# Two-bank chunks of products: all three passes into one bank, then all three into the other

### What is the reference?

```python
# x: (128, 128, 1024); subjects, adapter_idx: (128,)
def _L0(x, subjects, weights, bias):
    out = jnp.einsum('bct,bcd->bdt', x, weights[subjects])
    return out + bias[subjects][:, :, None]

def _L1(x, W, A, Bm, scalings, adapter_idx):
    H = jnp.einsum('btd,od->bto', x, W)                       # 1024 x 1024 weights
    xa = jnp.einsum('btd,brd->btr', x, A[adapter_idx])        # rank 16
    delta = jnp.einsum('btr,bor->bto', xa, Bm[adapter_idx])
    return H + delta * scalings[adapter_idx][:, None, None]

x = x + _L0(x, itok_B_0_7, L0_cond_weights, fside_8xS_0)
x = x + _L1(x, L1_cond_W, L1_cond_A, L1_cond_Bm, L1_cond_scalings, itok_B_0_6)
```

### What was edited?

The loop over the banks goes outside the loop over the passes. The matmuls, their operands and their number stay; only their order within a chunk of X or Z changes. Before it was left and right bank for each pass; after it is three passes into the left bank, then three into the right. The chunks of Y keep their order.

```diff
-                for n, (a, b) in enumerate(PASSES):
-                    if CHAIN[i] == Y:
-                        parts = [(Y_BANK, w_narrow[:, NARROWS[i], k, b, :])]
-                    elif NARROWS[i] is not None:
-                        parts = [(banks[:, h, 0:Q], w_narrow[:, NARROWS[i], k, b, Q * h:Q * (h + 1)]) for h in range(2)]
-                    else:
-                        moving = w_first[:, k, b, :] if i == 0 else w_wide[:, WIDES[i], k, b, :]
-                        left = Q + 2 * RANK if i == 0 else Q + RANK
-                        parts = [(banks[:, 0, 0:left], moving[:, 0:left]), (banks[:, 1, 0:Q], moving[:, left:left + Q])]
-                    for to, moving in parts:
+                for h in range(1 if CHAIN[i] == Y else 2):
+                    for n, (a, b) in enumerate(PASSES):
+                        if CHAIN[i] == Y:
+                            to, moving = Y_BANK, w_narrow[:, NARROWS[i], k, b, :]
+                        elif NARROWS[i] is not None:
+                            to, moving = banks[:, h, 0:Q], w_narrow[:, NARROWS[i], k, b, Q * h:Q * (h + 1)]
+                        else:
+                            row = w_first[:, k, b, :] if i == 0 else w_wide[:, WIDES[i], k, b, :]
+                            left = Q + 2 * RANK if i == 0 else Q + RANK
+                            to, moving = (banks[:, 0, 0:left], row[:, 0:left]) if h == 0 else (banks[:, 1, 0:Q], row[:, left:left + Q])
                         last = nc.tensor.matmul(to, xs[:, i, a, k, :], moving,
                                                 start=(FIRST[i] and k == 0 and n == 0), stop=(k == KC - 1 and n == 2), skip_group_check=True)
```

### What did one profiled run look like?

One profiled execution on the slowest core, in us unless ns is written; L12 is line 12 of the kernel. 1 busy time (PEld: TensorE's weight loads), 2 busy tenths in 40 slices (PEclk: granted clock), 3 DMA queues, 4 the chain that ended last, 5 costly groups with the idle time before them and its releaser, 6 DMA issues.

```text
span 1618.0 us, 36919 instructions
## 1 busy us (share of the span) xinstructions
PE 1574.9 (97%) x10678; PEld 1459.1 (90%) x10678; DVE 989.9 (61%) x1637; ACT 755.4 (47%) x1755; POOL 337.4 (21%) x535
## 2 busy tenths in 40 slices
PE   4599999999999999999999999999999999999998
PEld 4499999999999999999999999999999999999997
DVE  7665665665655656656656656656656656655663
ACT  4344444444444444444444444444444444444443
POOL 4221121121121121121221221221221221221220
PEclk9899999999999999999999999999999999999999
DMA  4233333333333333333333332333333333333331
GB/s 163 82 139 106 115 123 106 114 123 106 113 124 106 113 125 105 115 125 104 115 125 103 116 124 104 116 121 105 118 118 107 118 116 110 116 115 112 113 127 68
DMA packets 91782, 185.04 MB, mean 114 GB/s; under 512 B 16586, under 2 KB 49764, under 8 KB 91772
## 3 DMA queue, kind: packets, MB, share of 16 engines
q1 hardware_dynamic: 91772, 184.92, 33.9%
HBM read 116.07 MB, written 68.79 MB: 114 GB/s over the span
## 4 chain that ended last, share of the span: by engine, by line
PE 95%; DVE 2%; DMA 1%; issue 1%; ACT 0%; SPq 0%; POOL 0%; DVEq 0%; POOLq 0%
PE bank L809 79%; PE bank L848 11%; PE bank L850 4%; PE bank L841 2%; DVE w_narrow L608 1%; DVE raw_w L608 0%; DMA raw_w<-wt_dram 0%; DVE xs L608 0%; DVE w_wide L608 0%; DMA scratch_v<-b_now 0%; DVE s L611 0%; DVE s_raw L608 0%; DVE w_first L608 0%; PE bank L902 0%; DVE raw_ab L734 0%
## 5 line engine op out<-in xcount | busy, mean ns | idle before, releaser
L809 PEld LDWEIGHTS bank<-w_wide,xs 128*128 128x128 f32 x4608 | 599.5, 190 | 34.2 <-DVE xs L608 8.7
L809 PE MATMUL bank<-w_wide,xs 128*128 128x272 f32 (+1 forms) x4608 | 616.9, 286 | 12.6 <-DVE s L611 8.2
L809 PE MATMUL bank<-w_narrow,xs 128*128 128x512 f32 (+1 forms) x3072 | 569.4, 338 | 1.4 <-DVE w_narrow L608 1.4
L809 PEld LDWEIGHTS bank<-w_narrow,xs 128*128 128x128 f32 x3072 | 469.1, 190 | 62.3 <-issue 1.6
L809 PE MATMUL bank<-w_first,xs 128*128 128x288 f32 (+1 forms) x1536 | 217.4, 291 | 16.9 <-POOL w_wide L358 16.9
L848 PE MATMUL bank<-g,n_now 128*128 128x512 f32 x768 | 219.9, 394 | 0.2 <-DVE zt L608 0.2
L809 PEld LDWEIGHTS bank<-w_first,xs 128*128 128x128 f32 x1536 | 200.4, 190 | 16.9 <-issue 16.9
L608 DVE TENSOR_TENSOR xs<-x_raw,xs 128x512 fp32r<-128x512 f32 x256 | 193.1, 754 | 10.4 <-ACT xs L423 3.7
L367 POOL TENSOR_TENSOR n_raw<-n_raw,ident 128x128 f32<-128x128 f32 x128 | 92.4, 740 | 441.6 <-DMA n_raw<-w_dram 441.6
L608 DVE TENSOR_TENSOR xs<-s_raw,xs 128x512 fp32r<-128x512 f32 x192 | 140.3, 731 | 67.5 <-ACT xs L423 67.4
L423 ACT ACTIVATE o_sb<-bank 128x512 f32<-128x512 f32 x256 | 151.4, 592 | 58.6 <-PE bank L850 58.6
(11 more groups left out here) (72 smaller groups left out, 1086.6 us busy)
## 6 DMA issues: line engine op xcount, KB each, us to landing
x_raw<-xt_dram SPq DMA_DIRECT2D x128, 512.0 KB, 3.3
out_dram<-o_sb SPq DMA_DIRECT2D x128, 512.0 KB, 2.7
b_now<-scratch_b SPq DMA_DIRECT2D x384, 64.0 KB
a_raw<-at_dram SPq DMA_DIRECT2D x128, 64.0 KB, 2.3
n_raw<-w_dram SPq DMA_DIRECT2D x128, 64.0 KB, 1.9
raw_w<-wt_dram SPq DMA_DIRECT2D x4, 1024.0 KB, 7.1
b_now<-scratch_v SPq DMA_DIRECT2D x128, 12.0 KB
zt<-scratch_bias SPq DMA_DIRECT2D x128, 1.5 KB
```

The source lines that it names most:

```text
L809: last = nc.tensor.matmul(to, xs[:, i, a, k, :], moving, start=(FIRST[i] and k == 0 and n == 0), stop=(k == KC - 1 and n == 2), skip_group ...
```

### How long did it take before?

| | |
|---|---|
| median of 3 runs | 1619.38 us (1618.97 to 1619.83) |
| profiled execution | 1619.84 us, span 1618.0 us |
| granted TensorE clock, mean | 0.995 of full speed |
| PE matmul busy | 1574.9 us, 97%, 10678 instructions |
| PE weight load busy (overlaps) | 1459.1 us, 90%, 10678 instructions |
| DVE / ACT / POOL busy | 61% / 47% / 21% |
| DMA | 185.04 MB, mean 114 GB/s |

### What happened to the run time?

The edit hardly moved the run time (+0.15%).

The kernel took 1621.96 us (median of 22 runs, 1621.19 to 1623.03) against 1619.43 us before (22 runs, 1618.59 to 1620.95). The ratio is 1.0015, 95% interval 1.0008 to 1.0021: slower by 2.5 us, within the band of 0.2%, but clear of zero.

A forecast was written before the change was run, and what follows sets the result against it. The prediction took TensorE to bound the kernel, so only the distance between matmuls counts. Unchanged distance gave 1619 us, plus 1 us for the lean of the slower rival: 1620 us, range 1611 to 1638 us.

The forecast's parts named there:

- That TensorE bounds the kernel: In steady work matmuls have no idle time ahead of them; one pair's chain, 24.32 us, lies almost wholly on matmuls.
- The likeliest case: All 7680 two-bank matmuls (120 a pair, 64 pairs) keep their distance: 1619 us; chance of within 0.2%: 0.45.
- a lean to the slower side: 1 us added to the 1619 us of unchanged distance, for the rival in which two-bank matmuls get slower.
- The reading on which it rested: Y's 512-column matmuls take 15 ns over their columns, two-bank ones 11; if longer matmuls cause this, the change is worth nothing.
- The strongest way to the slower side: Tile changes or staying in one bank cost each two-bank matmul up to 4 ns, 31 us in all; chance of slower 0.33.
- The chances: For the whole kernel's time: 0.22 for faster, 0.45 for within 0.2%, 0.33 for slower.

### Why was the prediction nearly right, and where it failed?

A pair below is one turn of the loop over the batch, 63 in all. Its length is read from the start of the same matmuls 24 or 33 turns apart in each trace.

- **That TensorE bounds the kernel, and that only the distance from one matmul to the next can change the time, was right.** A pair of the loop went from 24.320 to 24.360 us, with TensorE busy in all of the 1500 us from 100 to 1600 us in both; 63 pairs at 40 ns are the 2.5 us by which 1619.43 became 1621.96 us.
- **The likeliest case, an unchanged distance of the two-bank matmuls (1619 us, and 1 us added as a lean to the slower side), was off in size: 0.6 us forecast over the 1619.43 us of before, 2.5 us measured.** An unchanged distance holds for 72 of the 120 two-bank matmuls of a pair. With the new order in products 3, 4 and 6 alone the kernel took 1619.52 us against 1619.53, and the pair 24.320 us, as before. It fails for the 48 of products 0 and 2: with the new order there alone it took 1622.34 us and 24.360 us a pair, the full cost of the change.
- **The reading on which it rested, that the single-bank chunks (512 columns) take 15 ns over their columns, and the two-bank ones 11, because the matmul is longer, was wrong.** The timeline of the kernel before, in which the x36 are the 24 matmuls of product 4 (256 columns) and the 12 of product 5 (512):

```profile
793.04 3.80 PE L809 MATMUL bank<-w_wide,xs 128*128 128x272 f32 x30
796.68 5.78 PE L809 MATMUL bank<-w_narrow,xs 128*128 128x256 f32 x36
```

  and of the kernel after:

```profile
793.44 3.80 PE L809 MATMUL bank<-w_wide,xs 128*128 128x272 f32 x30
797.08 5.78 PE L809 MATMUL bank<-w_narrow,xs 128*128 128x256 f32 x36
802.69 1.61 PE L809 MATMUL bank<-w_wide,xs 128*128 128x272 f32 x12
```

  From the first row to the second it is 3.64 us in both kernels. Within the x36, the starts averaged over 59 pairs give 120.0 ns for each of product 4's 256-column matmuls in its last two chunks, and 226.7 ns for the 512 columns in the last seven matmuls of product 5. Ahead of those seven, just behind the 256 columns, stand five of 228 to 236 ns, and four of them are among the eleven from which the 15 ns were read. At 2.4 GHz (the granted clock was 1.00 there) the steady 120.0 and 226.7 ns are 13.3 ns over the columns at both widths. So a longer matmul pays no more over its columns. What stands apart is the mixed chunk of 272 and 256 columns: product 3 takes 121.1 ns a matmul for 264 columns on average, 11.1 ns over. That is so in both orders; the traces show it and don't say by what means. The comparison between the single-bank and the two-bank chunks thus told nothing about banks or tiles. The Trainium skill ("TensorE: Matmul & The Clock Gate", section "Back-to-back issue gap") gives N/2.4 + 2.5 ns as the gap of an isolated matmul of N columns at full clock. An estimate by that formula is 109 ns for 256 columns and 216 ns for 512; in this dense stream it was 120.0 and 226.7 ns, longer at both widths.
- **The strongest way to the slower side, up to 4 ns a matmul for changing the stationary tile more often or for staying in one bank (1635 to 1650 us), was wrong in its mechanism and its size.** In product 4, once it runs steadily, both orders take 720.0 ns for six matmuls, and so do two orders that change either the tiles alone or the banks alone. With these in all the two-bank products, alternating banks with the tiles in the new order cost 47 ns a pair (1622.28 us), runs in a bank with the tiles in the old order cost 47 ns as well (1622.50 us), and both together 40. And the old order mirrored in products 0 and 2, right bank ahead of left, with tiles and alternation exactly as they were, cost 87 ns a pair and took 1625.01 us against 1619.57. A price of a bank run or of a tile change can't explain that.
- **The chances** were 0.45 for within 0.2% and 0.33 for slower by more; the outcome, 0.15% slower, is within. The slower side was the heavier one, but for a reason that doesn't hold, so that the forecast leaned the right way was luck.

The main cause of the 2.5 us, which are 40 ns in each of 63 pairs, is the new order in products 0 and 2, between whose chunks the finishing matmuls of the previous pair stand. With the new order in these two products alone the kernel took 1622.34 us and lost all 40 ns; with it in the three others alone it took 1619.52 us and lost none.

What is lost belongs to the sequence and not to single matmuls. The new order in the three chunks directly ahead of an output cost nothing (24.320 us a pair, 1619.38 us), in the five other chunks of these two products 27 ns (24.347 us a pair; the time, 1621.00 us against 1619.65, is by itself not clear of noise), and in all eight 40. The old order mirrored in these products cost 87. Of the six other arrangements that were tried with the outputs in place, the old order beats five, by 27 to 87 ns a pair. Two of these, the half orders at 47 ns, stood in all the two-bank products, so it isn't shown in which of them their cost arises.

With three of the four outputs moved out of these products the old and the new order still differ, by 20 ns (24.360 and 24.380 us a pair), so an output among the chunks isn't needed for all of the cost. The starts suggest that product 0's part stays and product 2's goes, but that split isn't shown: the move itself cost the old order 40 ns.

Left open is what in the chip makes these nanoseconds: neither the idle times nor the chain show a wait. The two products weren't changed one at a time, and three features of theirs weren't taken apart: the mixed widths beside matmuls of 512 and 128 columns, the semaphore waits that TensorE passes there more often, and what a weight load finds going on when it is read. A kernel without those waits wasn't tried, as the waits guard the buffers.

### What carries over to other kernels?

When an engine is full and its stream deterministic, the order of independent matmuls can still be worth something: here 27 to 87 ns of a loop body of 24.32 us, 0.1 to 0.4%. Here it belonged to the whole sequence, and such an effect is found by trying orders and measuring the period of the loop in a trace, not by adding up prices. Compare the distance between the same instruction many iterations apart (here 24 pairs) instead of busy times: it resolved 1 ns in 24.32 us, where 22 single runs of the kernel before scattered over 0.15%. Ahead of a price per instruction drawn from two different streams, look for a stretch in which one property alone differs.

### What did the runs show that was not expected?

- The loop's body takes the same time from pair to pair on TensorE, within 1 ns, in every one of these kernels, although VectorE, ScalarE and the DMA queues work beside it.
- The periods of the eleven traces are 24.320, 24.347, 24.360, 24.367, 24.380 and 24.407 us. Their distances from the first, 27, 40, 47, 60 and 87 ns, are all near multiples of 6.67 ns (4, 6, 7, 9 and 13 of them), which is 16 cycles at 2.4 GHz. That is a regularity in the numbers; its cause wasn't tested.
- Starts can fall behind and catch up without any effect on the end: with the new order directly ahead of the outputs the starts were 27 ns late at the end of the second chunk of product 2 (against the kernel before), 10 ns early at the start of product 3, and at 0.0 by the next pair. The Trainium skill ("Perfetto Trace Analysis", section "Tensor Engine Instruction (MATMUL, LD_WEIGHTS)") says that the profiler reports as the start of a TensorE instruction the moment at which it begins to prefetch its data. That would allow starts to move while the array's work doesn't; no run here shows the array itself.
- The chunks with mixed widths (272 and 256 columns) of product 3 run closer to their columns, 11.1 ns over per matmul, than the steady ones of 256 columns throughout in product 4, 13.3 ns over.
